# Layer 0's score loop: shift, exponential, output product and the turns of the attention one to two slots later

**Profiler page.** One profiled execution on the slowest core, in us unless ns is written; L12 is line 12 of the kernel. 1 busy time (PEld: TensorE's weight loads), 2 busy tenths in 40 slices (PEclk: granted clock), 3 DMA queues, 4 the chain that ended last, 5 costly groups with the idle time before them and its releaser, 6 DMA issues.

```text
span 1184.0 us, 27731 instructions
## 1 busy us (share of the span) xinstructions
PE 870.9 (74%) x11832; PEld 553.8 (47%) x11832; DVE 738.5 (62%) x1373; ACT 578.5 (49%) x942; POOL 427.7 (36%) x259
## 2 busy tenths in 40 slices
PE   3978986497787898568677798658778678554676
PEld 1566763253345675225335676325333567322233
DVE  6867685766545686666653868566652677563651
ACT  3225772632363776442254677263235477360254
POOL 5105563034321756022531466204341086501430
PEclk8988997799998999778998999779999887676899
DMA  7901110194023111069004121009502311009000
GB/s 273 251 2 38 56 39 19 56 318 151 2 56 82 48 57 38 1 198 309 20 2 108 47 66 39 19 12 316 188 2 56 82 66 57 20 16 310 33 2 9
DMA packets 52411, 102.60 MB, mean 87 GB/s; under 512 B 6216, under 2 KB 40152, under 8 KB 48424
## 3 DMA queue, kind: packets, MB, share of 16 engines
q1 hardware_dynamic: 52288, 100.83, 28.4%
HBM read 70.95 MB, written 29.87 MB: 85 GB/s over the span
## 4 chain that ended last, share of the span: by engine, by line
PE 43%; DVE 26%; ACT 11%; issue 9%; DMA 5%; POOL 4%; SPq 1%; DVEq 0%; ACTq 0%; POOLq 0%
DVE R L1511 4%; PE PS L665 4%; PE PS L645 4%; PE PS L650 4%; POOL RG L532 4%; PE PS L732 3%; PE PS L894 3%; PE PS L827 3%; PE PS L812 3%; DVE M L1663 3%; ACT RG L1252 2%; PE PS L725 2%; DMA QR<-d_e 2%; DVE FB L1351 2%; DVE FB L1348 2%
## 5 line engine op out<-in xcount | busy, mean ns | idle before, releaser
L532 POOL TENSOR_TENSOR RG<-RG,MB 128x1024 f32<-128x1024 f32 x96 | 227.8, 2402 | 166.4 <-DMA MB<-d_m 139.1
L1511 DVE TRANSPOSE_TENSOR_REDUCE R<-RG 128x32 f32<-128x1024 f32 x128 | 158.2, 1240 | 91.6 <-ACT RG L1149 89.6
L1149 ACT ACTIVATE RG<-PS 128x512 f32<-128x512 f32 x256 | 145.9, 601 | 107.7 <-PE PS L732 82.9
L1663 DVE TENSOR_REDUCE M<-PS 128x1 f32<-128x512 f32 (+3 forms) x176 | 108.5, 638 | 110.7 <-PE PS L847 110.3
L1107 ACT ACTIVATE RG<-RG 128x1024 f32<-128x1024 f32 x128 | 134.5, 1061 | 22.0 <-POOL RG L532 21.7
L725 PE MATMUL PS<-QBD,KS 128*128 128x64 bf16 x2048 | 104.0, 201 | 13.9 <-DMA QR<-d_e 11.9
L767 PE MATMUL PS<-RG,VP 128*32 128x64 f32 x4096 | 89.7, 233 | 31.0 <-ACT RG L1107 30.8
L1252 ACT ACTIVATE RG<-PS 128x384 f32<-128x384 f32 (+1 forms) x192 | 89.5, 543 | 45.5 <-PE PS L880 44.9
L725 PEld LDWEIGHTS PS<-QBD,KS 128*128 128x128 bf16 x2048 | 89.6, 103 | 38.4 <-issue 29.8
L732 PE MATMUL PS<-QR,ET 128*128 128x32 bf16 x2560 | 105.1, 194 | 0.0
L1195 ACT ACTIVATE TH<-PS,hb 128x512 f32<-128x512 f32 x32 | 22.0, 687 | 164.6 <-PE PS L817 164.6
(11 more groups left out here) (246 smaller groups left out, 1581.9 us busy)
## 6 DMA issues: line engine op xcount, KB each, us to landing
MB<-d_m SPq DMA_DIRECT2D x32, 512.0 KB, 3.7
MB<-d_w SPq DMA_DIRECT2D x16, 512.0 KB, 4.5
RG<-d_w SPq DMA_DIRECT2D x16, 512.0 KB, 12.3
d_c<-RG SPq DMA_DIRECT2D x28, 256.0 KB, 4.6
KS<-d_k SPq DMA_DIRECT2D x16, 384.0 KB, 5.8
QR<-d_e SPq DMA_DIRECT2D x8, 768.0 KB, 8.4
KS<-d_c SPq DMA_DIRECT2D x8, 768.0 KB, 8.6
QR<-d_c SPq DMA_DIRECT2D x8, 768.0 KB, 9.5
```

Of the source, the lines that this page charges most:

```text
L532: nc.gpsimd.tensor_tensor(tile, tile, MB[:, u % 2, :], ALU.subtract).then_inc(sub_pool, 1)
L1149: A(tile[:, :, g * NQ:(g + 1) * NQ], bank(B_S + n % NSB).rearrange("p (h q) -> p h q", h=H), ACT.Copy).then_inc(sc_copied, 1)
L1511: V.tensor_reduce(R1[:, kb, :], tile.rearrange("p (a c) -> p a c", c=32), AX.X, ALU.max, apply_transpose=True).then_inc(red_done, 1)
L1663: V.tensor_reduce(M1[:, :].rearrange("p (h t) -> p h t", t=T)[:, h0:h0 + heads, tile], bank(bank1(i), heads * width).rearrange("p (a k) -> ...
```

**Timings so far.**

| what | value |
|---|---|
| time, median of 3 runs | 1181.0 us (1179.87 to 1182.09) |
| profiled execution: its time, its span | 1185.78 us, 1184.0 us |
| busy: PE, DVE, ACT, POOL | 870.9, 738.5, 578.5, 427.7 us |
| mean granted TensorE clock | 0.882 |
| exponential, ScalarE L1107, x128 | 134.5 us, mean 1061 ns |
| shift on GpSimd, L532, x96 | 227.8 us, mean 2402 ns |
| shift on VectorE, L1535, x32 | 51.0 us, mean 1595 ns |
| output product, TensorE L767, x4096 | 89.7 us |
| chain that ended last, by engine | PE 43%, DVE 26%, ACT 11%, issue 9%, DMA 5%, POOL 4% |

**Reference program.**

```python
def _L0_attn_ref(hidden_states, ...):
    q, k, v = proj(Wq, bq), proj(Wk, bk), proj(Wv, bv)
    scores = jnp.einsum('bhqd,bhkd->bhqk', q, k)
    scores = scores + jnp.einsum('bhqd,qkd->bhqk', q, rel_pos)
    scores = scores / np.sqrt(HEAD_DIM).astype(np.float32)
    attn = jax.nn.softmax(scores, axis=-1)
    local_ctx = jnp.einsum('bhqk,bhkd->bhqd', attn, v)
    global_attn = num / den[..., None]
    combined = gate * local_ctx + (1.0 - gate) * global_attn
    out = combined.transpose(0, 2, 1, 3).reshape(b, s, D_MODEL)
    return out @ Wo.T + bo

# in reference(), for each of the two layers
s = _L0_attn_ref(xn, ...)
g = _silu(_L0_ffn_ref(xn, ...))
x = x + s * g
```

**Patch.** The constants that place the steps in the slots change: the shift on VectorE from 9 to 10, the exponential from 8 to 10, the output product from 9 to 11, the copy of the output from 12 to 14, the three turns from 17, 19, 21 to 19, 21, 23. The number of slots follows, 46 to 48. The mixing moves from slot 39 to 40 and FFN step 9 from slot 37 to 38. The turns share one PSUM bank with the transposes of the maxima, whose order against them changes; so the transpose of an even unit from the fifth on waits for CN instead of CT, and the turn back waits for the maxima of that unit.

```diff
--- before.py
+++ after.py
@@ -95,16 +95,16 @@
 
 
 SLOTS0 = NU * T
-AT_MAX, AT_SUB, AT_EXP, AT_PV, AT_EVAC = 4, 9, 8, 9, 12
-AT_NATURAL, AT_BACK, AT_OUT = 17, 19, 21
+AT_MAX, AT_SUB, AT_EXP, AT_PV, AT_EVAC = 4, 10, 10, 11, 14
+AT_NATURAL, AT_BACK, AT_OUT = 19, 21, 23
 NSLOT0 = (NU - 2) * T + AT_OUT + 1
-AT_MIX = 39
+AT_MIX = 40
 
 
 FFN_STEPS = 2 * (E + 1)
 LOOP_AT = {(6, 9, 13, 17, 21, 25, 29, 33)[s]: s for s in range(8)}
 LOOP_STEPS = len(LOOP_AT)
-FFN_AT = {**LOOP_AT, 35: 8, 37: 9}
+FFN_AT = {**LOOP_AT, 35: 8, 38: 9}
 TAIL_STEPS = len(FFN_AT)
 
 ORDER1 = (1, 0)
@@ -738,7 +738,7 @@
             def max_transpose(b, v):
                 pe.wait_ge(m1_ready, due(m1_ready, b, v + 1))
                 if v >= 4 and v % 2 == 0:
-                    pe.wait_ge(ct_ready, due(ct_ready, b, (v - 4) // 2 + 1))
+                    pe.wait_ge(cn_ready, due(cn_ready, b, (v - 4) // 2 + 1))
                 elif v >= 5:
                     pe.wait_ge(ss_ready, due(ss_ready, b, (v - 5) // 2 + 1))
                 elif v:
@@ -781,6 +781,7 @@
 
             def back(b, c):
                 pe.wait_ge(cn_ready, due(cn_ready, b, c + 1))
+                pe.wait_ge(m2_ready, due(m2_ready, b, min(2 * c + 5, NU)))
                 nc.tensor.transpose(bank(B_MISC, P), CN[:, :], w("ident")).then_inc(back_ps, 1)
 
             def attn_out(b, c):
```

**Effect.** Slower: a run takes 6.3% more time than it did.

The changed kernel takes 1257.69 us (median; 1249.41 to 1263.12) against 1181.55 us (median; 1179.87 to 1188.11) of the kernel before: slower, ratio 1.0633, 95% interval 1.0581 to 1.0685. The prediction was 1173 us.

The account below looks back on a forecast made before the run. TensorE was taken to bound batches 0 to 2's score loops, and waits between GpSimd's shift, exponential and product batch 3's. Terms -6 - 6 + 4 = -8 us gave 1173 us from 1181, range 1163 to 1185.

Parts of the forecast that it names:

- the waits of the maxima's transpose: Every second maxima transpose from the fifth unit on waits for CN, not CT: +1 us a batch, +4 us in all.
- The gain that was forecast in batch 3: Batch 3's score loop: some two thirds of the exponential's 9.3 us wait for GpSimd's shift comes back, -6 us.
- The gain forecast in batches 0 to 2: Score loops: half of 2.9 us product waits back, two output products leave the loop; about -2 us each, -6 in all.
- my strongest way to the other side: Mixing pushed 2 us a batch, CN waits 1 us in 8 places, batch 3 gains 6: 1191 us; slower 0.19.
- TensorE sets the pace: Score loops of batches 0 to 2: TensorE busy 31.47 of 35 us late in batch 1's loop at full clock.
- the stretch behind the loop: Behind the score loop, TensorE busy only 19.54 of 31 us; it gets two slots more, for which nothing was added.

**Why the prediction was wrong.**

The main cause of the 76 us, in one sentence: the change moved VectorE's shift into the time in which GpSimd shifts the next unit's tiles and right ahead of the next maxima, and it put the turn of the output between the maxima and TensorE's transpose of them, which now waits for the turn's result CN, so that all waits of this transpose rose from 21.0 to 74.9 us in TensorE's queue and the clock fell behind the longer stops. Step by step from 1183.2 us of the kernel before: with the turns alone moved it took 1223.23 us, with exponential and product later on top 1218.07 us, and with the shift later on top, which is the whole change, 1257.69 us.

Cutting GpSimd's shifts to 64 of 1024 columns, with nothing moved, took the changed kernel from 1257.69 to 1205.41 us and its three long loops from 329.4 to 298.1 us. Putting the shift back one slot and the turns behind the transpose took it to 1200.16 us and these loops to 282.3 us; before they were 269.4 us.

**The step that failed: the waits of the maxima's transpose.** I had put the new wait for CN at 0.5 us more in two places of a batch, +4 us in all, from the old wait for CT, the turned output's copy. With the turns alone changed the kernel took 1223.23 us, +40 us, and the waits rose from 7.3 us for CT to 35.5 us for CN, in 8 places each. In the changed kernel the waits for CN measured 38.1 us; 17.5 us of them went by before the maxima themselves were there, and 20.6 us are the turn's. In batch 1's loop all waits of that transpose rose from 5.5 to 17.8 us. Three things were left out of the term:

- The turn's four VectorE operations now stand between the maxima and the transpose. With GpSimd's shifts cut, where nothing stretches them, they took 1.08 us in each place.
- Beside GpSimd's shift two of the four are stretched. I took the length of VectorE's instructions from where they stood before. With the turns alone moved, the last addition took 2.0 to 2.1 us instead of 0.29 in all eight places, and the scaling of the reciprocals up to 2.2 us instead of 0.23. In the whole change, where VectorE comes to them later, the addition was stretched in three of the eight places and the scaling in six. With the transpose released before that addition, the turns alone cost 19 us over before, not 40.
- A stop of TensorE can be paid for twice. With the turns alone moved, after 3.6 us without work the granted clock was 0.50, and two matmuls took 2.06 us instead of 1.10; the work behind this one stop took 2.2 us more, beside 2.5 us more of waiting. In the changed kernel each of the six waits for CN in the loops of batches 0 to 2, of 3.9 to 5.8 us, was followed by 4 us at a mean granted clock of 0.50 to 0.63. The mean clock in these loops fell from 0.91, 0.93 and 0.95 to 0.84, 0.85 and 0.85.

**A term that was missing: the shift one slot later.** The forecast had no price at all for it. In its old slot it took 1.18 us (the median) and in batches 0 to 2 mostly ended before GpSimd began; in the new one its median is 1.99 us and its longest 3.34 us, it comes in the same slot as an FFN step's two VectorE operations, and both stand ahead of the next maxima. In the changed kernel the waits of the transpose that ended with the maxima rose from 13.7 to 24.9 us, and the part before the maxima in the other waits from 4.5 us (in those for CT) to 17.5 us (in those for CN). With the shift alone put back the changed kernel took 1218.07 us, and its long loops lost 29.8 us. The turns alone (+32.8 us in these loops) and this (+29.8 us) make 62.6 us, the growth measured being 60.0.

The Trainium skill, GPSIMD Engine Reference, "Specifications", says that GpSimd shares its SBUF interfaces with VectorE and contends with instructions of VectorE that run in a 2-port perf mode or have two SBUF inputs. By the second half of that rule the shift (RG and MB) and the addition (CN and G) are hit, and the FFN product (FB from SBUF, the other input from PSUM) is not. The trace agrees: beside GpSimd's shift the first took 3.05 us instead of 1.18 and the second 2.05 us instead of 0.29, while the FFN product took 0.686 to 0.690 us in all its 72 executions, GpSimd busy or not. The scaling of the reciprocals has one tensor input and was stretched too, up to 2.34 us; no trace shows in which mode it ran. In the run with GpSimd's work cut away, the longest shift is 1.31 us and all additions take 0.29 us: it is GpSimd and not the new place that stretches them.

**The gain that was forecast in batch 3 did come in the waits, not in the time.** I had said that the exponential's 9.3 us of waiting for GpSimd would shrink and 6 us come back. The wait fell to 2.4 us and the product's from 8.0 to 2.9 us, but the loop shortened by 1.4 us only, as 8.8 us of waits for CN came in. With the turns behind the transpose and the shift back, batch 3's loop took 76.1 us against 80.2, 4.1 us less. With exponential and product later on top of the moved turns and nothing else, it took 77.5 us against 80.0, 2.5 us less. So the mechanism was right, and these single executions give it 2.5 to 4.1 of the 6 us.

**The gain forecast in batches 0 to 2 was not found.** I had said that two output products leave a crowded loop and half of 2.9 us of waits comes back, 2 us a batch. The change left each product one slot behind its exponential, as before, and each slot of the steady loop holds one of each wherever they start. With the exponential and product later on top of the moved turns, ScalarE's wait for GpSimd fell from 23.7 to 6.3 us over the whole kernel, but the product's wait for the exponential rose from 26.4 to 31.4 us. With the turns changed and everything else as before these loops took 302.2 us; with exponential and product two slots later on top, 299.6 us. That is 2.6 us for three batches, and the two kernels' times (1223.23 and 1218.07 us, ratios 1.0346 and 1.0313 with intervals that overlap) are not told apart.

**What was right:** TensorE sets the pace in the loops of batches 0 to 2, and the stretch behind the loop had nearly room enough for the two slots more: of the 68.3 us that the span grew, 58.6 are in the loops, 5.6 between the loops and behind the last, and 4.1 ahead of the first. Even my strongest way to the other side, 1191 us, named the CN waits, at 1 us in each of 8 places; in the changed kernel 2.6 us in the mean are the turn's and 2.2 us the late maxima's. It had no place for the shift or for the stretching beside GpSimd.

**What stays open.** The last kernel, with the turns behind the transpose and the shift back, took 1200.16 us beside 1188.62 us of the kernel before (ratio 1.0128, 1.0061 to 1.0195); its long loops are 12.9 us over those of before. Its new waits of the turn on TensorE (11.2 us in 8 places) are the likely part; that was not tried. Nor was the clock's share of the whole loss measured by itself: 2.2 us at one stop is read from one trace, and with the shift put back one stop of 3.0 us was followed by full clock.

**What to carry to other kernels.**

When a step is moved by a slot in a software pipeline, ask of every engine what the step will now stand ahead of in its queue, and what runs beside it on the engine that shares memory access with it; its duration in the old place is not its duration in the new one. In this kernel the steps of VectorE with two inputs in SBUF belong in the gaps of GpSimd's work, and whatever TensorE waits for belongs ahead of them. The 15 us that ScalarE waited less for GpSimd (21.7 to 6.3 us) were worth little beside a stop of a few us, once a unit, on TensorE, the pacing engine, whose clock can fall behind it.

**What the runs showed of the hardware.**

- A tensor_tensor of VectorE with both inputs in SBUF is held by a GpSimd tensor_tensor beside it: 128x1024 f32 took up to 3.34 us instead of 1.18, and 128x128 f32 took 2.05 instead of 0.29 us. A unit's three shifts on GpSimd lose in turn about 1 us (8.02 instead of 7.03 to 7.08 us).
- In these traces the one that starts first keeps its time: of the 48 shifts and last additions on VectorE in the changed kernel, those that began inside a GpSimd tensor_tensor were stretched, and no others. A shift on VectorE that began 0.12 us ahead of GpSimd's took 1.18 us, and GpSimd's beside it 3.31 instead of 2.37 us (changed kernel, 116.06 us). An addition that began 0.45 us into GpSimd's 2.36 us ended 0.14 us after it (turns alone, 140.72 us).
- A tensor_scalar of 16 columns from SBUF to SBUF is held as well: with the turn in slot 20 its median was 0.716 and its longest 2.371 us, where it had taken 0.236 us at most.

```profile
L1546 DVE TENSOR_SCALAR RDN<-RDN,cols x16: 234/716/2371, 141.6 to 1044.1; 128x16 f32<-128x16 f32 x16
```

- After a stop of 3.6 us at full clock TensorE was granted 0.50 for the next 3.9 us and 0.74 in the mean of the 4 us behind it; after a stop of 1.0 us it kept 1.00. The length of the stop alone does not decide it: in the changed kernel a stop of 2.2 us at full clock (ending at 136.12 us) was followed by 4 us at 0.50, and with the shift put back, after a stop of 3.0 us at full clock (ending at 173.16 us) TensorE kept 1.00 for the next 8 us.
